# Selections after both halves of the scores, and output scaling one body later

**Profile.** The page is one execution under the profiler, slowest core; times in us unless marked ns, Lnnn a source line. Parts: engine busy times, 40 slices in busy tenths (PEclk is TensorE's granted clock), DMA queues, the critical chain, the costliest instruction groups (busy, mean ns, idle before and its releaser), DMA issues. The chain is left out here.

```text
span 1145.6 us, 20740 instructions
## 1 busy us (share of the span) xinstructions
PE 1045.7 (91%) x6284; PEld 817.6 (71%) x6287; DVE 839.8 (73%) x1751; ACT 587.1 (51%) x1079; POOL 599.0 (52%) x530
## 2 busy tenths in 40 slices
PE   3899999999999699999999999999979999996675
PEld 3677777777777577878787787878768888884343
DVE  4566766776766467777676767777779999997886
ACT  2343343343343266566565555565555555554676
POOL 3531540540530245565656565655649999996432
PEclk9799999999999799999999999999989999998789
DMA  5520000000000053231222222223100000000001
GB/s 141 135 68 8 14 16 7 14 16 7 14 7 1 1 171 117 78 97 56 93 70 86 72 81 67 95 59 104 38 1 1 1 0 0 0 0 1 10 27 37
DMA packets 72421, 51.88 MB, mean 45 GB/s; under 512 B 38404, under 2 KB 57094, under 8 KB 72374
## 3 DMA queue, kind: packets, MB, share of 16 engines
q1 hardware_dynamic: 71110, 50.45, 15.3%
q10 hardware_dynamic: 1264, 0.85, 0.3%
HBM read 49.04 MB, written 2.24 MB: 45 GB/s over the span
## 5 line engine op out<-in xcount | busy, mean ns | idle before, releaser
L1025 POOL TENSOR_TENSOR act<-act,WB 128x512 f32<-128x512 f32 (+1 forms) x176 | 227.0, 1292 | 188.1 <-ACT act L987 188.0
L1059 DVE TENSOR_TENSOR HL<-bank,HH 128x512 fp32r<-128x512 f32 x192 | 132.6, 690 | 105.6 <-ACT HH L992 102.1
L992 ACT CAST HH<-bank 128x512 fp32r<-128x512 f32 x192 | 112.6, 586 | 109.4 <-DVE bank L1055 100.4
L636 POOL TENSOR_TENSOR QB<-QH,one 128x512 bf16<-128x512 f32 x64 | 64.9, 1041 | 190.8 <-ACT QH L594 190.6
L987 ACT ACTIVATE act<-bank 128x512 f32<-128x512 f32 x192 | 115.2, 600 | 61.3 <-PE bank L926 59.1
L1055 DVE TENSOR_TENSOR bank<-bank,act 128x512 f32<-128x512 f32 x192 | 132.7, 691 | 8.4 <-POOL act L1025 6.6
L1433 ACT ACTIVATE HH<-bank 128x512 fp32r<-128x512 f32 x128 | 76.7, 600 | 79.3 <-PE bank L1386 78.2
L1211 POOL TENSOR_TENSOR masked<-same,chl 128x512 fp32r<-128x512 f32 x64 | 84.1, 1315 | 17.2 <-DVE same L1202 17.2
L156 POOL TENSOR_TENSOR dev<-MV,half 128x4 f32<-128x4 f32 x32 | 34.4, 1076 | 97.7 <-POOLq L416 45.0
L1487 DVE SCALAR_TENSOR_TENSOR HL<-bank,HH 128x512 fp32r<-128x512 f32 x128 | 83.3, 679 | 2.2 <-ACT HH L1433 2.1
L1466 POOL TENSOR_TENSOR acc<-acc,part 128x512 f32<-128x512 f32 x56 | 78.7, 1405 | 6.0 <-DVE part L1495 4.4
(11 more groups left out here) (239 smaller groups left out, 2647.1 us busy)
## 6 DMA issues: line engine op xcount, KB each, us to landing
WB<-wmem SPq DMA_DIRECT2D x64, 256.0 KB, 3.2
WB<-wmem SPq DMA_DIRECT2D x32, 170.0 KB
X<-in_x SPq DMA_DIRECT2D x4, 512.0 KB, 10.3
st_t<-in_ctx SPq DMA_DIRECT2D x16, 128.0 KB, 2.8
st_v<-in_ctx SPq DMA_DIRECT2D x64, 32.0 KB, 2.2
nat<-in_L_ffn_W SPq DMA_DIRECT2D x4, 512.0 KB
nat<-in_itok_BxS2xS SPq DMA_DIRECT2D x16, 128.0 KB, 3.6
nat<-in_ctx SPq DMA_DIRECT2D x16, 128.0 KB, 7.6
```

Source lines behind the costliest of these rows:

```text
L992: act.copy(HH[0:m, v % HD, :], U2.bank(v)[0:m, :]).then_inc(s_hi, 1)
L1025: pool.tensor_tensor(act1[0:m, v % HD, :], act1[0:m, v % HD, :], WB[0:m, s % SLOTS, :], ALU.mult).then_inc(s_gated, 1)
L1059: dve.tensor_tensor(HL[0:m, v % HD, :], U2.bank(v)[0:m, :], raw(HH[0:m, v % HD, :]), ALU.subtract).then_inc(U2.free, 1)
```

**Timings so far.**

| | before |
|---|---|
| median of three executions | 1147.1 us |
| the profiled execution | 1147.34 us |
| its span | 1145.6 us |
| TensorE (PE) busy | 1045.7 us, 91% |
| weight loads (PEld) | 817.6 us, 71% |
| VectorE (DVE) busy | 839.8 us, 73% |
| ScalarE (ACT) busy | 587.1 us, 51% |
| GpSimd (POOL) busy | 599.0 us, 52% |

**Task.**

```python
def _L0_xattn_ref(q, kv, Wq, Wk, Wv, Wo, bo):
    ...
    scores = jnp.einsum('bhnd,bhmd->bhnm', qh, kh) * scale
    attn = jax.nn.softmax(scores, axis=-1)
    out = jnp.einsum('bhnm,bhmd->bhnd', attn, vh)
    ...
def _L1_ffn_ref(x, w_gate, w_up, w_down):
    ...
    gate = jax.nn.silu(_bitlinear(x, w_gate))
    up = _bitlinear(x, w_up)
    return _bitlinear(gate * up, w_down)
x = x + _L0_xattn_ref(_layernorm(x, axis=-1), ctx_512, ...)
x = x + _L0_ffn_ref(_layernorm(x, axis=-1), ...)
x = x + _L1_xattn_ref(_layernorm(x, axis=-1), ctx_512, itok_BxS2xS_0_7, ...)
x = x + _L1_ffn_ref(_layernorm(x, axis=-1), ...)
```

**Modification.** In phase 1 the six score products of the second half now stand ahead of the wait for `mT` and of the first half's selections. In phase 4 the step "add" (scaling by ScalarE, addition by GpSimd) of chunk c - 1, which stood near the end of body c, becomes that of chunk c - 2 and stands behind the second gate and up step. The step "factor", which makes `dd` on VectorE, goes from there to the place behind all up and down steps. One more body stands ahead of the loop, and one more "add" behind the last body.

```diff
@@ phase 1, scoresT on TensorE (inside "for i in range(2)")
                                             pe.matmul(to[:, :, b * S:(b + 1) * S], w[:, j * BPT + b, :], v[:, hs, q],
                                                       start=(b == 0 and m == 0), stop=False, skip_group_check=True)
-                                    if i == 0:
-                                        A.wait_read(pe, c * AN + 3 * j + 2)
+                                A.wait_read(pe, c * AN + 3 * j + 2)
+                                for i in range(2):
+                                    to = T.bank(k + i)[:, :].rearrange("p (h q) -> p h q", h=4)
                                     for h in range(4):
                                         ins = pe.matmul(to[:, h, :], sel[:, 4 * i + h, :, :].rearrange("p a c -> p (a c)"),
                                                         mT[:, :], start=False, stop=(h == 3), skip_group_check=True)
@@ phase 4
-                def body4(c, ups, downs, more, further, do):
+                def body4(c, ups, downs, adds, more, further, do):
...
-                        if (stage, j) == ("up", 1) and downs:
-                            do("factor", 0, c - 1)
+                        if (stage, j) == ("up", 1) and adds:
+                            do("add", 0, c - 2)
+                    if downs:
+                        do("factor", 0, c - 1)
                     if more:
                         do("scales", 0, c + 1)
...
-                    if downs:
-                        do("add", 0, c - 1)
                     if ups:
                         do("requant", 0, c)
@@ run4
-                    body4(0, True, False, True, True, do)
+                    body4(0, True, False, False, True, True, do)
+                    body4(1, True, True, False, True, True, do)
                     clear()
-                    with eng.Fori(1, CHUNKS - 2) as c:
-                        body4(c, True, True, True, True, do)
+                    with eng.Fori(2, CHUNKS - 2) as c:
+                        body4(c, True, True, True, True, True, do)
                         clear()
...
-                    body4(CHUNKS, False, True, False, False, do)
+                    body4(CHUNKS, False, True, True, False, False, do)
+                    do("add", 0, CHUNKS - 1)
@@ "largest" on VectorE
                                 U.wait_read(dve, n + CT - 1)
+                                positive(dve, s_dd, c)
```

More of the change, by code:

```diff
@@ L1594, in run4 @@
                     do("norm", 0, 1)
-                    body4(0, True, False, True, True, do)
+                    body4(0, True, False, False, True, True, do)
+                    body4(1, True, True, False, True, True, do)
                     clear()
-                    with eng.Fori(1, CHUNKS - 2) as c:
-                        body4(c, True, True, True, True, do)
+                    with eng.Fori(2, CHUNKS - 2) as c:
+                        body4(c, True, True, True, True, True, do)
                         clear()
-                    body4(CHUNKS - 2, True, True, True, False, do)
-                    body4(CHUNKS - 1, True, True, False, False, do)
-                    body4(CHUNKS, False, True, False, False, do)
+                    body4(CHUNKS - 2, True, True, True, True, False, do)
+                    body4(CHUNKS - 1, True, True, True, False, False, do)
+                    body4(CHUNKS, False, True, True, False, False, do)
+                    do("add", 0, CHUNKS - 1)
                 def positive(eng, sem_, value):
```

**Outcome.** Change in run time: -0.44%.

The kernel after the change takes 1141.47 us (median of six executions, 1138.98 to 1142.06) against 1146.45 us before (1144.76 to 1147.48, also six executions). The ratio is 0.9956, with a 95% interval of 0.9943 to 0.9969: it is faster by 0.44%, or 5.0 us. The profiled execution took 1141.69 us.

A forecast was written before the change was run, and what follows sets the result against it. The prediction took TensorE to set the pace in phase 1 and the path in phase 4 to run through ScalarE. It summed 1147.1 - 7.5 - 1.3 = 1138.3 us, with a range of 1134 to 1144.5 us.

The forecast's parts named there:

- Phase 1, forecast 7.5 us off: TensorE in phase 1: one turn there and back fewer saves about 0.30 us a tile, 9.6 us for 32, taken as 7.5.
- The later exponential: Phase 1: the first half's exponential starts about 0.7 us later, but transpositions precede the products needing it; little new waiting.
- Phase 4, forecast 1.3 us off: ScalarE path in phase 4: first silu some 0.35 us earlier, last silus about 0.3 us later; 1.3 us gained over eight bodies.
- Bodies in which the transpositions end later than the last silu keep the 0.35 us; others gain nothing, or lose a little: Phase 4: which bodies keep the first silu's 0.35 us earlier start, given last silus about 0.3 us later.
- The rival: Turns cost TensorE nothing extra; phase 4's moved scaling delays each body 0.4 us: about 1150.5 us; chance of slower 0.05.

**Why the prediction was right, and where it was not.**

The forecast was 1138.3 us with a range of 1134 to 1144.5, and 1141.47 us was measured: the side and the range were right, the gain of 5.0 us was smaller than the 8.8 us forecast. Of its two terms one held, in part by luck, and the other had the wrong sign.

**Phase 1, forecast 7.5 us off: right.** The main cause of the measured outcome is that TensorE turns less often between fp32r score products and bf16 selections. The reasoning was that each turn there and back costs about 0.30 us, that TensorE sets the pace here, and that some of 9.6 us would be lost elsewhere. One tile's scores and selections went from 2.44 to 2.16 us, 0.28 us or 9.0 us for 32 tiles, of which TensorE gave 2.1 us back in waits for VectorE's division of the previous results. That the 2.1 us taken off for losses fit these waits is luck: the prediction worked out no size for a loss, and named another wait, for the exponential. With only this part of the change the kernel took 1138.56 us, a ratio of 0.9934, 7.7 us less than before; in the profiles the order is worth 6.7 to 7.0 us, and the first tile, at another granted clock, took 0.1 to 1.8 us less than before. With the wait for the maxima put back between the two halves it took 1138.23 us, so the later wait has no share in it. A selection reads 32 partitions and a score product 128; the Trainium skill, "TensorEngine Tiling (Array Packing)", section "Key Properties", says that changing the tiling mode drains TensorE. The gaps of 0.1 us at each turn agree, but the two also differ in type, and no run here parts the two.

**The later exponential, forecast to bring little new waiting: right.** The selections of the first half end later by a half's products, and the exponential of the tile shown starts 0.43 us after the first selection. It runs beside four transpositions, which begin at 216.33, and the value products begin at 216.92 with no idle time shown ahead of them. Over phase 1 only weight loads of the value products waited for it, 3.0 us in 18 waits of 0.2 us at most.

**Phase 4, forecast 1.3 us off: wrong.** The prediction was that with the scaling out of the way the first silu starts 0.35 us earlier in each body. That came in part: in one pair of bodies it started 1.21 us behind the start of the conversion of its input on ScalarE (1089.23 to 1090.44), against 1.49 us before (1106.64 to 1108.13), 0.28 us earlier; but the last silu ended 4.66 us behind that start, against 4.61 us. The step that failed is "Bodies in which the transpositions end later than the last silu keep the 0.35 us; others gain nothing, or lose a little". It followed the scaling on ScalarE, and not the addition on GpSimd that the scaling releases. That addition (1.27 us) came to run beside a step of VectorE, the scaling of 128x4 values for the next chunk's quantisation, which then took 0.95 to 1.10 us in place of 0.17 us in three bodies. Three times about 0.86 us is 2.6 us on VectorE, and phase 4 became 1.8 us longer in the trace (92.4 to 94.2 us). With only this part of the change the kernel took 1147.89 us, 1.6 us more than before, and the step was long in the same three places. With the addition held until VectorE was past that step, and the scaling left where the change puts it, the kernel took 1137.87 us, 3.6 us less than with the whole change.

The delay most likely reaches the end because VectorE sets the pace of the bodies in which its requantisation (four scalings of 128x512 values) overlaps GpSimd's normalisation and takes 3.2 to 3.3 us, not 1.68 us; there were two of these before and two after. From one body's first product with the silu to the next body's, VectorE took 10.94 us in the body with the 0.95 us step (1091.34 to 1102.28), against 10.16 us for such a body before (1109.05 to 1119.21): 0.78 us more, the same 0.78 us that the step grew by. TensorE waited 2.13 us for it there, against 1.09 us at the same place of such a body before, and its products of 128x512 took 0.39 us ahead of that wait and 0.61 us behind it, in both kernels; the granted clock over phase 4, which changes between 1.2 and 2.4 GHz, was 0.77 against 0.81 before. These rows show the chain in one pair of bodies; what each link is worth by itself was not measured, nor why 1.8 us and not 2.6 us were lost.

**The rival, that the turns cost nothing by themselves and that the scaling between the silus holds up ScalarE by 0.4 us a body: not so.** One turn there and back less took about 0.28 us off each tile but the first, and with the scaling left in its new place and only the addition held, the loss in phase 4 was gone. (The prediction's 1150.5 us for this rival is 1147.1 us and eight bodies of 0.4 us, which make 1150.3 us.)

**What to carry to other kernels.**

On TensorE, group products of one kind: where products of one type and row count alternate with others on an engine that sets the pace, count the turns in the timeline and multiply by the gap that they show, and look which engine will be waited for next. When an operation moves, follow what it releases on the other engines too: here an addition on GpSimd that is off the path itself cost 1.6 us where it was moved alone, and the whole change came out 2.9 us behind its phase 1 part, because it came to run beside a short VectorE step that is on the path. Here one more wait, on the semaphore that VectorE raises right behind that step, put the addition past it and took 3.6 us off. Look for the price in the trace before: a step that is longer in one place than elsewhere, and ends when an operation of another engine ends, shows it.

**What the runs showed of the hardware that was not expected.**

A VectorE step of 128x4 values stretched from 0.17 us to between 0.95 and 1.12 us when it began during a GpSimd addition of 128x512 values, and ended within 0.03 us of it; a like step (the last chunk's `dd`) stretched from 0.23 to 1.24 us already before the change; a reduction and a three-operand product from PSUM that overlapped such an addition kept their times (0.68 us, and 1.41 us for two). Whether it was held up went by when it began: with the addition starting 0.5 us behind it, both had their usual times, 0.17 and 1.27 us.
